# A four-layer graph network: the last group's epilogue in two pieces of four blocks with two stores, and the last row group's base of sums read two units sooner

## What was changed

1. The last run is closed chunk by chunk (chunk of 512 columns, four blocks), so that its first chunk can be taken first. Its projection, scaling, bias, relu and residual go in two pieces of four blocks, each with a semaphore of its own, and each piece has its own store of 256 KB. The projection of the first piece waits for the first chunk's take alone.
2. The own term of that epilogue (the `(1 - a) * h` part: `own` on DVE, `turn_self` on PE, `add_own` on DVE) is placed at units 316, 317 and 319 instead of 319, 319 and 322.
3. The base of the last row group's sums is read at unit 69 instead of 71; the part's sums and its `h_high` and `h_low`, placed relative to it, move by the same two units, to ahead of unit 72 on their engines.

```diff
@@ -185,8 +185,10 @@
 HANDED_ON = {r.before: r for r in sorted(RUNS, key=lambda r: r.first)
              if r.before is not None and r.first == r.before.closed and r.before.last >= SWEEP}
 OPENED_BY_CHUNK = {r.first for r in HANDED_ON.values()}
-CLOSED_BY_CHUNK = {r.last for r in HANDED_ON}
-HANDED_NO = {r: n for n, r in enumerate(sorted(HANDED_ON, key=lambda r: (r.last, HANDED_ON[r].p, r.p)))}
+CLOSED_BY_CHUNK = {r.last for r in HANDED_ON} | {UNITS - 1}
+LAST_RUN = max(RUNS, key=lambda r: r.last)
+assert LAST_RUN.p == L3 and LOADS[UNITS - 1][3] == [L3] and UNITS - 1 not in OPENED_BY_CHUNK
+HANDED_NO = {r: n for n, r in enumerate(sorted(HANDED_ON, key=lambda r: (r.last, HANDED_ON[r].p, r.p)) + [LAST_RUN])}
@@ -206,6 +208,7 @@
 ACT_NEW_AT = (8, 10)
 OWN_AT = {L1: 0, L3: -1}
 ADD_OWN_AT = (2, 2)
+LAST_OWN_AT = (-4, -3, -1)
 RESIDUAL_AT = {L0: 5, L1: 13, L2: 6, L2T: 6, L3: 6}
 STATS_AT = {L0: (5, 5), L1: (13, 13), L2: (6, 7)}
 NORM_AT = {L0: 7, L1: 15, L2: 8}
@@ -217,7 +220,7 @@
 ROW_STATS_AT = (1, 2, 1, -2)
 ROW_COPY_AT = (17, 2, 2, 1)
 ROW_SPREAD_AT = (1, 1, 1, 1)
-ROW_BASE_AT = (4, 6, 5, 4)
+ROW_BASE_AT = (4, 6, 5, 2)
 PART_SUM_AT = [3, 0, 1, 0, 2, 1, 1, 0, 0, 0, 0]
 PART_HIGH_AT = [1, 1, 3, 2, 4, 4, 2, 2, 2, 3, 3]
 PART_LOW_AT = [2, 2, 2, 1, 0, 3, 2, 2, 2, 3, 3]
@@ -417,6 +420,12 @@
             return t[:, g * GB:(g + 1) * GB, :]
 
         halves = [range(GB // 2), range(GB // 2, GB)]
+
+        def pieces(e):
+
+            if e.run is LAST_RUN:
+                return [(True, range(0, CB)), (False, range(CB, GB))]
+            return [(False, range(GB))]
 
         def blocks(flat):
             return flat.rearrange("p (b f) -> p b f", f=F)
@@ -566,9 +578,14 @@
                     sp.dma_start(alpha_col[:, :], alpha.partition_broadcast(P)).then_inc(rows_in, 16)
             for e in EPILOGUES:
                 if e.p == L3:
-                    sp.wait_ge(x_new, before(e, PROJ) + 1)
-                    sp.dma_start(group(out, e.g), group(x, e.g)).then_inc(stored, 16)
-            sp.wait_ge(stored, 16 * NG)
+                    for first, blocks_of in pieces(e):
+                        if first:
+                            sp.wait_ge(first_x_new, 1)
+                        else:
+                            sp.wait_ge(x_new, before(e, PROJ) + 1)
+                        mine = slice(e.g * GB + blocks_of.start, e.g * GB + blocks_of.stop)
+                        sp.dma_start(out[:, mine, :], x[:, mine, :]).then_inc(stored, 16)
+            sp.wait_ge(stored, 16 * sum(len(pieces(e)) for e in EPILOGUES if e.p == L3))
 
 
         @block.gpsimd
@@ -658,13 +675,17 @@
                 nc.scalar.copy(hsT, banks(2)).then_inc(selfT_ready, 1)
 
             def scale_projection(e):
-                act.wait_ge(projected, before(e, PROJ) + 1)
                 wait(act, x_new, before(e, PROJ))
                 act.wait_ge(degrees_done, 2 if e.p == L2T else 1)
-                for b in range(GB):
-                    last = nc.scalar.activation(upd[:, bass.ts(b, F)], bank(b // CB)[:, bass.ts(b % CB, P)], ACT.Copy,
-                                                scale=scale[e.p][:, e.g * GB + b:e.g * GB + b + 1])
-                last.then_inc(scaled, 1)
+                for first, blocks_of in pieces(e):
+                    if first:
+                        act.wait_ge(first_projected, 1)
+                    else:
+                        act.wait_ge(projected, before(e, PROJ) + 1)
+                    for b in blocks_of:
+                        last = nc.scalar.activation(upd[:, bass.ts(b, F)], bank(b // CB)[:, bass.ts(b % CB, P)], ACT.Copy,
+                                                    scale=scale[e.p][:, e.g * GB + b:e.g * GB + b + 1])
+                    last.then_inc(first_scaled if first else scaled, 1)
 
             def message(e):
                 act.wait_ge(msg_done, before(e, (L1,)) + 1)
@@ -923,10 +944,10 @@
 
                 v = before(e, PROJ)
                 xg = group(x, e.g)
-                if e.p in ACT_SCALED:
+                if e.p == L0:
+                    dve.wait_ge(projected, v + 1)
+                elif e.run is not LAST_RUN:
                     dve.wait_ge(scaled, before(e, ACT_SCALED) + 1)
-                else:
-                    dve.wait_ge(projected, v + 1)
                 if e.p == L0:
                     dve.wait_ge(bias_added, sum(at <= BIAS_AT[e.g] for at in BIAS_AT))
                     dve.wait_ge(d_ready, e.g + 1)
@@ -936,12 +957,20 @@
                             scalar=scale[L0][:, e.g * GB + b:e.g * GB + b + 1], in1=xg[:, b, :],
                             op0=ALU.mult, op1=ALU.add)
                 elif e.p == L3:
-                    nc.vector.tensor_tensor(blocks(upd), blocks(upd),
-                                            brow[:, BR3, :].unsqueeze(1).to_broadcast([P, GB, F]), ALU.add)\
-                        .then_inc(biased, 1)
-                    dve.wait_ge(biased, before(e, (L3,)) + 1)
-                    last = nc.vector.scalar_tensor_tensor(out=xg, in0=blocks(upd), scalar=0.0, in1=xg,
-                                                          op0=ALU.max, op1=ALU.add)
+                    for n, (first, blocks_of) in enumerate(pieces(e)):
+                        if first:
+                            dve.wait_ge(first_scaled, 1)
+                        else:
+                            dve.wait_ge(scaled, before(e, ACT_SCALED) + 1)
+                        mine = slice(blocks_of.start, blocks_of.stop)
+                        nc.vector.tensor_tensor(blocks(upd)[:, mine, :], blocks(upd)[:, mine, :],
+                                                brow[:, BR3, :].unsqueeze(1).to_broadcast([P, len(blocks_of), F]), ALU.add)\
+                            .then_inc(biased, 1)
+                        dve.wait_ge(biased, before(e, (L3,)) + n + 1)
+                        last = nc.vector.scalar_tensor_tensor(out=xg[:, mine, :], in0=blocks(upd)[:, mine, :], scalar=0.0,
+                                                              in1=xg[:, mine, :], op0=ALU.max, op1=ALU.add)
+                        if first:
+                            last.then_inc(first_x_new, 1)
                 else:
                     last = nc.vector.tensor_tensor(xg, xg, blocks(upd), ALU.add)
                 last.then_inc(x_new, 1)
@@ -969,9 +998,9 @@
                 nc.vector.tensor_tensor(group(x, e.g), group(x, e.g), blocks(banks(2)), ALU.add).then_inc(x_gru, 1)
 
             def epilogue(e, at):
-                if e.p in SELF and at == OWN_AT[e.p]:
+                if e.p in SELF and at == (LAST_OWN_AT[0] if e.run is LAST_RUN else OWN_AT[e.p]):
                     own(e)
-                if e.p == L3 and at == ADD_OWN_AT[e.run.has_partial]:
+                if e.p == L3 and at == (LAST_OWN_AT[2] if e.run is LAST_RUN else ADD_OWN_AT[e.run.has_partial]):
                     add_own(e)
                 if e.p in PROJ and at == RESIDUAL_AT[e.p]:
                     residual(e)
@@ -1084,17 +1113,18 @@
 
             def project(e):
 
-                sum_taken(pe, e.run)
                 wait(pe, x_new, before(e, PROJ))
                 wait(pe, new_sum, CH * before(e, (L1,)))
                 pe.wait_ge(rows_saved, NG)
                 if e.p == L3:
                     pe.wait_ge(self_added, before(e, (L3,)) + 1)
-                source = hsT if e.p == L2 else y
-                for b in range(GB):
-                    last = nc.tensor.matmul(bank(b // CB)[:, bass.ts(b % CB, P)], source[:, bass.ts(b, P)],
-                                            w(WEIGHT[e.p]), start=True, stop=True)
-                last.then_inc(projected, 1)
+                for first, blocks_of in pieces(e):
+                    sum_taken(pe, e.run, 0 if first else CH - 1)
+                    source = hsT if e.p == L2 else y
+                    for b in blocks_of:
+                        last = nc.tensor.matmul(bank(b // CB)[:, bass.ts(b % CB, P)], source[:, bass.ts(b, P)],
+                                                w(WEIGHT[e.p]), start=True, stop=True)
+                    last.then_inc(first_projected if first else projected, 1)
 
             def message(e):
@@ -1130,7 +1160,7 @@
                 last.then_inc(mix_turned, 1)
 
             def epilogue(e, at):
-                if e.p in SELF and at == TURN_AT[e.p]:
+                if e.p in SELF and at == (LAST_OWN_AT[1] if e.run is LAST_RUN else TURN_AT[e.p]):
                     turn_self(e)
                 if e.p in PROJ and at == PROJECT_AT[e.p]:
                     project(e)
```

More of the change, by code:

```diff
@@ L478, in build_gnn @@
         projected = sem("projected")
+        first_projected = sem("first_projected")
         scaled = sem("scaled")
+        first_scaled = sem("first_scaled")
         biased = sem("biased")
         x_new = sem("x_new")
+        first_x_new = sem("first_x_new")
         msg_done = sem("msg_done")
```

## What the kernel has to compute

```python
# layer 0: GCN
A_hat = A + I;  d = A_hat.sum(axis=1) ** -0.5
x = x + (d[:, None] * A_hat * d[None, :] @ h) @ W0.T + b0
# layer 1: message and GRU
msg = relu((A @ h) @ W_msg.T + b_msg);  x = x + gru_cell(msg, h)
# layer 2: both directions
x = x + A / rowsum(A) @ h @ W_in + A.T / colsum(A) @ h @ W_out
# layer 3
Ap = a * A;  diag(Ap) += 1 - a;  inv = guarded 1 / Ap.sum(axis=1)
x = x + relu((inv[:, None] * Ap @ h) @ W3.T + b3)
```

## The kernel as it stood

| | |
|---|---|
| time, median of 3 runs (lowest to highest) | 1092.66 us (1092.13 to 1094.59) |
| profiled execution: its time, its span | 1090.07 us, 1088.3 us |
| TensorE matmul busy | 1033.1 us (95%) |
| VectorE, ScalarE busy | 866.0 us (80%), 737.1 us (68%) |
| mean DMA rate over the span | 309 GB/s |
| chain that ended last | PE 88%, DMA 6%, ACT 2%, DVE 2%, issue 1% |

### Profiler output for the unedited kernel

One profiled execution on the slowest core, in us unless ns is written; L12 is line 12 of the kernel. 1 busy time (PEld: TensorE's weight loads), 2 busy tenths in 40 slices (PEclk: granted clock), 3 DMA queues, 4 the chain that ended last, 5 costly groups with the idle time before them and its releaser, 6 DMA issues.

```text
span 1088.3 us, 13266 instructions
## 1 busy us (share of the span) xinstructions
PE 1033.1 (95%) x4624; PEld 836.8 (77%) x4624; DVE 866.0 (80%) x1125; ACT 737.1 (68%) x1059; POOL 55.5 (5%) x46
## 2 busy tenths in 40 slices
PE   1499999999999999999999999999999999999996
PEld 1378887788888777777777878888888888888885
DVE  5777888798666989745779889859866987699996
ACT  2788478764544874845567787858856986597773
POOL 0011112010000000000000000000000000000000
PEclk9999999999999999999999999999999999999999
DMA  9999999767575897744557899968997999699993
GB/s 382 422 421 419 421 417 380 296 232 270 196 263 198 321 339 267 257 161 162 199 222 280 323 386 333 376 241 321 374 360 270 349 372 379 240 347 371 350 341 133
DMA packets 47297, 337.25 MB, mean 310 GB/s; under 512 B 5376, under 2 KB 5632, under 8 KB 6784
## 3 DMA queue, kind: packets, MB, share of 16 engines
q1 hardware_dynamic: 47232, 336.42, 80.8%
HBM read 334.30 MB, written 2.10 MB: 309 GB/s over the span
## 4 chain that ended last, share of the span: by engine, by line
PE 88%; DMA 6%; ACT 2%; DVE 2%; issue 1%; SPq 0%; ACTq 0%; DVEq 0%
PE acc L1199 50%; PE acc L1228 25%; DMA raw<-a_rows 4%; PE E L1095 3%; PE E L1208 1%; PE E L1222 1%; DMA held<-a_rows 1%; PE E L1118 1%; PE E L1115 1%; PE acc L1158 1%; ACT a_high L734 1%; PE acc L1180 1%; DMA raw<-a_cols 1%; DVE a_low L1032 1%; PE E L1081 1%
## 5 line engine op out<-in xcount | busy, mean ns | idle before, releaser
L1032 DVE TENSOR_TENSOR a_low<-raw,a_high 128x1024 fp32r<-128x1024 f32 x530 | 617.4, 1219 | 131.0 <-PE acc L1228 74.7
L736 ACT CAST a_high<-raw 128x1024 fp32r<-128x1024 f32 x402 | 402.2, 1055 | 147.8 <-DMA raw<-a_rows 58.7
L1199 PE MATMUL acc<-a_high,h_high 128*128 128x512 f32 x1252 | 397.1, 398 | 22.9 <-DVE h_low L911 22.6
L1199 PE MATMUL acc<-a_high,h_low 128*128 128x512 f32 x1252 | 390.7, 393 | 0.0
L1228 PE MATMUL acc<-a_low,h_high 128*128 128x512 f32 x1240 | 333.8, 392 | 0.9 <-DVE a_low L1032 0.8
L1199 PEld LDWEIGHTS acc<-a_high,h_high 128*128 128x128 f32 x1252 | 232.5, 189 | 76.1 <-DVE h_low L911 23.2
L1228 PEld LDWEIGHTS acc<-a_low,h_high 128*128 128x128 f32 x1240 | 232.2, 189 | 51.6 <-DVE a_low L1032 2.6
L1199 PEld LDWEIGHTS acc<-a_high,h_low 128*128 128x128 f32 x1252 | 233.9, 189 | 49.3
L734 ACT ACTIVATE a_high<-raw 128x1024 fp32r<-128x1024 f32 x128 | 134.7, 1057 | 53.5 <-issue 34.4
L585 POOL TENSOR_TENSOR rstd<-veps,mhalf 128x8 f32<-128x8 f32 x12 | 27.2, 2265 | 749.7 <-DVE veps L763 749.7
L722 ACT ACTIVATE raw<-raw 128x1024 f32<-128x1024 f32 x38 | 39.9, 1053 | 26.8 <-DMA raw<-a_cols 26.8
(11 more groups left out here) (116 smaller groups left out, 556.4 us busy)
## 6 DMA issues: line engine op xcount, KB each, us to landing
raw<-a_rows SPq DMA_DIRECT2D x201, 1024.0 KB, 6.7
raw<-a_cols SPq DMA_DIRECT2D x91, 1024.0 KB, 5.9
held<-a_rows SPq DMA_DIRECT2D x15, 1024.0 KB, 12.2
held<-a_cols SPq DMA_DIRECT2D x9, 1024.0 KB, 16.3
x<-x_in SPq DMA_DIRECT2D x4, 512.0 KB, 14.4
out<-x SPq DMA_DIRECT2D x4, 512.0 KB, 5.6
par<-params SPq DMA_DIRECT2D x1, 707.5 KB, 13.8
brow<-rows SPq DMA_DIRECT2D x2, 64.0 KB, 11.5
```

Source lines behind the costliest of these rows:

```text
L736: nc.scalar.copy(target, source).then_inc(act_half, 1)
L1032: nc.vector.tensor_tensor(a_low[:, h % LOW, :], new[:, bass.ts(jb, GC)], a_high[:, h % HIGH, :].bitcast(F32), ALU.subtract).then_inc(dve_h ...
L1199: last = nc.tensor.matmul(acc[:, r.bank, bass.ts(c, BANK)], part[:, b, :], a_high[:, (JB * s + jb) % HIGH, bass.ts(c, BANK)], start=unit = ...
```

## On the chip

The edit saved 0.83% of the run time.

| | before | after |
|---|---|---|
| time, median (lowest to highest) | 1093.62 us (1092.13 to 1094.72) | 1082.87 us (1082.32 to 1085.06) |
| profiled execution: its time, its span | 1090.07 us, 1088.3 us | 1083.03 us, 1081.2 us |
| ratio, 95% interval | | 0.9917 (0.9900 to 0.9934) |

The kernel became faster: by the ratio 9.1 us (7.2 to 10.9; 0.83% of 1093.62). The kernel before, measured again beside the change, took 1093.62 us instead of the 1092.66 that the prediction started from. The two medians differ by 10.8 us, from four executions each.

The account below looks back on a forecast made before the run. TensorE, busy 95% of the span, was taken to bound the kernel. 4.2 us after the sweep and 3.7 at the end sum to 7.9 off 1092.66, 1084.8; with a small wait allowed, 1085.2 us, range 1083.3 to 1089.0.

Parts of the forecast that it names:

- the wait behind the sweep: After the sweep, TensorE's 2.48 us stand for the last h_low and the low clock behind it both go: 4.2 us.
- the end: After the last matmul, two pieces overlap as a pipeline: 3.2 us before the store, perhaps 0.5 from half a store, 3.7 us.
- some small wait: Allowance for a wait that may open somewhere, raising the forecast from 1084.8 to 1085.2 us.
- the stretch with a granted clock of 0.66: The 5 us behind TensorE's wait for h_low, at a mean between 1.2 and 2.4 GHz, costing about 1.7 us.
- the sum by stages: At the end, halves of 0.7, 1.03, 1.09, 0.62 and 0.61 us followed stage by stage, VectorE over at 1082.0: 3.2 us.
- The half store: At the kernel's end, storing half the last group after VectorE should give perhaps 0.5 us more.
- The slack that the prediction gave VectorE ahead of the last unit: About 1 us of free VectorE time before the last unit, to which the own term only moves.
- The strongest way to slower: Behind the sweep, heads delay conversions of units 72 and 73; late loads and low clock cost about 11 us; slower: chance 0.02.

## Review

### Why the prediction was right

It forecast faster, 1085.2 us (1083.3 to 1089.0), by 4.2 us from the wait behind the sweep and 3.7 us from the end, 7.9 in all. Measured were 1082.87 us and 9.1 us less (7.2 to 10.9). The median is 0.4 us below the range; applied to the 1092.66 us that the forecast started from, the ratio of 0.9917 gives 1083.6, inside it. Cause and direction were right; the hedge of 0.4 us against "some small wait" was for nothing. That the gain by times is 1.2 us above the 7.9 lies within its interval, so no further gain is shown.

**The main cause: TensorE no longer waits for the last part's `h_low`.** `h_low` is the low part of the last row group's normalised `h`; VectorE makes it from what ScalarE normalises just before (the heads), and unit 72 (one unit is one 1 MB tile of `adj`) is the first that multiplies with it. The kernel before let TensorE stand 2.48 us for it, because ScalarE did the heads only after converting unit 73. With the base of the sums read two units sooner the heads start 6.2 us sooner (5.1 were forecast), `h_low` is there 2.4 us before TensorE needs it, and the wait is gone. With this part of the change alone the kernel took 1086.42 us against 1091.44, 5.3 us less (3.9 to 6.7), and in its trace TensorE was through with unit 72 4.5 us sooner and began the end 4.6 us sooner, near the 4.2 forecast. One unit sooner gave the same (5.0 us less, 3.6 to 6.4), and one unit later cost 3.8 us (2.5 to 5.0), while the wait grew by 3.2. What counts is the time at which `h_low` is there, against TensorE's.

**The clock behind the wait belonged to the cost.** The prediction took 1.7 us for the stretch with a granted clock of 0.66. The first unit behind the wait took 4.89 us before and 3.21 after, 1.7 us less. In all three profiles with the wait (the kernel before, the change with the base put back, the base one unit later) the clock is low right behind it, and in none of the five without the wait: the granted clock from 196.5 to 201 us is 0.62, 0.67 and, where the longer wait shifts the matmuls, 0.52 from 199 to 205, against 1.00 in all five. The two levels are 1.2 and 2.4 GHz. The Trainium skill, "TensorE: Matmul & The Clock Gate", Part 1, says that the lower level is the default and that activity of the engine releases it; the traces agree, in that each of these three low stretches follows a wait of TensorE and is over, at 1.00 again, while TensorE works on. By times the clock's share shows twice: the wait by itself, 2.5 us, lies below the interval of 3.9 to 6.7, and with the base one unit later the 3.2 us of longer wait and the 0.6 us that unit 72 took longer make the 3.8 us measured, though 3.2 alone would lie inside that interval too.

**Why the two profiles show 7.1 us and not 9.1.** The profiles differ by 1088.3 - 1081.2 = 7.1 us. In the profile after, the clock fell behind a wait of 1.91 us at 623 us that all eight profiles have (1.7 to 1.9 us), and it didn't fall in the stretch from 178 to 184 us, where it is 0.72 before. In rows: TensorE comes through with unit 71 at 191.65 us instead of 193.01, through with unit 72 at 194.86 instead of 200.38, 5.5 us sooner, and closes the last sum at 1073.05 instead of 1076.88, 3.8 us sooner; the other 1.7 us are lost on the way, as much as one low stretch cost elsewhere. So such low stretches don't come behind the same waits in every trace. One profile of each kernel is therefore no measure of 1 or 2 us; the timed runs, with their intervals, are the better one.

**The end: 3.7 us forecast, 3.3 in the traces, 3.6 (2.2 to 4.9) by times.** The time is that of the changed kernel with the base of the sums put back, 1088.27 us against 1091.44. The overlap of the pieces is what brings it, and the sum by stages was near. Mis-sized was VectorE's end: forecast 5.1 us behind the close of the sum, measured 5.75. About 0.5 us went into the stages ahead of VectorE: between the first take's end and the projection 0.14 us, the half projection 1.14 us on the chain instead of 1.03, the half scaling 1.15 instead of 1.09, and between stages 0.02 to 0.11 us. The remaining 0.15 is VectorE's own: its four halves took 2.75 us, where the forecast's times left them 2.6 (1079.4 to 1082.0). A half of 512 columns takes 0.69 us, not the 0.61 or 0.62 of half an instruction, so halving costs VectorE about 0.08 us for each half here, 0.3 in all, of which the forecast's rounding had covered half. The half store was forecast at 0.5 us and is 0.6: with one store for the group, the end of the span came 3.0 us behind VectorE instead of 2.4. The Trainium skill, "DMA: Bandwidth & Descriptors", Anatomy of one DMA, gives for DMAs that GpSimd issues about 2.0 us fixed plus the bytes at 436 GB/s; as an estimate from this that makes 2.6 us for 256 KB and 3.2 us for 512 KB. The stores here are issued by SyncE, and their shortest landings are 2.0 and 2.6 us, so the difference of 0.6 agrees and the fixed part is less, about 1.4 us by the same division (an estimate).

**The own term moved for nothing.** The own term is the `(1 - a) * h` part of the last sum, moved a few units sooner. The prediction counted no gain from it. With it back at its old place the changed kernel took 1082.67 us, 8.9 us less than before (7.5 to 10.4). The slack that the prediction gave VectorE ahead of the last unit, about 1 us, was 0.5: its last `a_low` is over at 1071.43 us, the product that reads it starts at 1071.98. It was enough.

**The strongest way to slower didn't happen.** It had ScalarE's heads push back the conversions of units 72 and 73 by 3.6 us, so that loads come late and TensorE waits for them; that way would have led to 1095.8 us. The conversion of unit 72 did move, from 185.36 to 187.89 us, 2.5 us, but TensorE came to that unit at 191.65 without a wait, and was busy for the whole of 183 to 212 us.

### What to carry to other kernels

Here the bounding engine had one isolated wait in a long busy stretch, and nothing downstream took the gain back: the wait was worth its length and the slower matmuls behind it. Move the producer only as far as needed; here one unit was enough, with 0.6 us to spare, and the second unit and the earlier own term brought nothing that shows. At the end of a kernel, where nothing overlaps, two pieces through take, projection, scaling and store turned 11.4 us into 8.2; count each half at its measured length, not at half of the whole.

### What the runs showed of the hardware

Nearly equal waits of TensorE didn't always have the same effect on its clock. Behind the wait of 1.7 to 1.9 us between 620 and 634 us the clock fell in two of the eight profiles (granted 0.91 from 620 to 640 us) and stayed at 1.00 in the other six; in the stretch from 178 to 184 us, just behind the 0.84 us wait for the copied row sums and the tiny matmuls that follow it, it was low in six of eight (0.50 to 0.72) and 1.00 in two. The wait of 2.48 us had a low stretch behind it both times, and the one of 5.68 us the only time. Each profile is of another kernel, so that one kernel's profiles differ in this way from execution to execution isn't shown; the mean granted clock of its timed executions does differ (0.993 to 0.996 in the four of the changed kernel), and why a given wait has a low stretch behind it stays open. The windows of the kernel before and of the change with one store for the last group, over the same stretch, show the two cases; the second fits 36 matmuls where the first fits 25:

```profile
178.00:184.00 6.00, 6.00 (x25) 4.96 (x25) 5.67 (x9) 5.39 (x11) 0.00 (x0) 0.72 0.97 365
```

```profile
178.00:184.00 6.00, 6.00 (x36) 5.24 (x36) 5.93 (x11) 6.00 (x13) 3.77 (x3) 1.00 0.88 325
```
